# Layer 1 of a four-layer kernel: the token softmax's division moved behind the value products

## The diff under test

The token softmax's exponentials are no longer divided by their sums before the value products; the unnormalised exponentials are multiplied with the values, and the mix (256 columns in place of 512) is multiplied by the reciprocal sums afterwards (`divide`). Subtraction of the maximum and the exponential run by block, and the value products of a block wait only for that block's exponentials. TensorE's F0 waits for the divided mix. The word lists of layer 1 change on TensorE, ScalarE, VectorE and GpSimd.

```diff
@@ -87,7 +87,7 @@
 
 
 ORDER = [
-    "A0 O0 F0 M0 F1 A1 A3 O1 E0 M1 F2 E1 F3 M2 Y E2 V0 V1 M3 E3 M4 F4 E4 V2 V3 M5 E5 F5 E6 V4 V5 M6 E7 M7 V6 V7 "
+    "A0 O0 F0 M0 F1 A1 A3 O1 E0 M1 F2 E1 F3 M2 Y E2 V0 V1 M3 E3 M4 F4 E4 V2 V3 M5 E5 F5 E6 M6 V4 V5 M7 E7 V6 V7 "
     "A2 T0",
     "A0 O0 A1 O1 Y M0 E0 M1 E1 M2 E2 V0 V1 M3 E3 M4 E4 V2 V3 M5 E5 F0 V4 V5 F1 T0 A2",
     "A0 O0 F0 O1 A1 F1 F2 M0 F3 M1 F4 F5 M2 F6 F7 M3 E0 M4 E1 M5 E2 F8 V0 V1 M6 E3 E4 M7 E5 V2 V3 F9 T0 V4 V5 E6 "
@@ -109,20 +109,19 @@
     "stack place store",
 ]
 SCALAR_ORDER = [
-    "A0 F0 high load on E0 middle F2 E1 E2 router E3 scale F4 E4 E5 F5 E6 E7 oz A2 tokens T0",
+    "A0 F0 high load on E0 middle F2 E1 router E2 E3 scale F4 E4 E5 F5 tokens0 E6 tokens1 E7 oz A2 T0",
     "load A0 on high E0 E1 middle E2 E3 E4 E5 F0 oz F1 T0",
     "load A0 F0 on F1 high F2 F3 middle F4 F5 F6 F7 E0 E1 router E2 E3 E4 E5 T0 E6 E7 oz",
     "load A0 on F0 hidden high E0 choice E1 middle E2 E3 E4 E5 oz T0",
 ]
 VECTOR_ORDER = [
-    "O0 M0 F1 rest A3 M1 M2 F3 mix0 gate M3 finish M4 mix1 M5 scores0 stats M6 scores1 softmax_in M7 T0 "
-    "softmax_out",
+    "O0 M0 F1 rest A3 M1 mix0 M2 F3 sums mix1 gate M3 divide stats M4 finish scores0 in0 M5 scores1 in1 M6 M7 T0",
     "stats O0 A1 M0 rest finish M1 M2 M3 M4 M5 F0 F1 T0 A2",
     "stats O0 F0 A1 F1 F2 rest M0 F3 M1 route_in F4 F5 M2 F6 F7 M3 M4 M5 route F8 M6 M7 F9 sum T0 finish A2",
     "stats O0 A1 finish M0 R0 rest M1 M2 chosen M3 M4 M5 F1 T0 A2",
 ]
 GPSIMD_ORDER = [
-    "base values0 x1 lowest values1 products0 products1 rstd norm",
+    "base values0 values1 x1 lowest products0 products1 rstd norm",
     "base rstd norm lowest",
     "base rstd norm lowest",
     "base rstd norm lowest choose",
@@ -353,7 +352,7 @@
                 L.score_ready, L.score_read = sem(q + "score_ready"), sem(q + "score_read")
                 L.value_ready, L.value_read = sem(q + "value_ready"), sem(q + "value_read")
                 L.token, L.att_in, L.att_exp = sem(q + "token"), sem(q + "att_in"), sem(q + "att_exp")
-                L.att_ready, L.xx_ready = sem(q + "att_ready"), sem(q + "xx_ready")
+                L.mix_ready, L.xx_ready = sem(q + "mix_ready"), sem(q + "xx_ready")
                 L.sq2_ready, L.sv2_ready, L.r2_ready = sem(q + "sq2_ready"), sem(q + "sv2_ready"), sem(q + "r2_ready")
             if l in (1, 2):
                 L.gated = sem(q + "gated")
@@ -622,7 +621,7 @@
             def stage_f0(n, p, s, k):
                 if k == 0:
 
-                    pe.wait_ge(L.value_read, 2 * n + 2)
+                    pe.wait_ge(L.mix_ready, n + 1)
                 if k in (1, 2, 3):
 
                     read(pe, L, n, "F", k - 1)
@@ -878,9 +877,9 @@
                     read(act, L, n, "F", k - 2)
                 act.activation(B.sg[:, k % 2, 0:width], tile[:, 0:width], ACT.Silu).then_inc(L.gated, 1)
 
-            def token_exp(m, p, s):
-                act.wait_ge(L.att_in, m + 1)
-                act.activation(B.att[p], B.att[p], ACT.Exp, scale=SCALE).then_inc(L.att_exp, 1)
+            def token_exp(m, p, b):
+                act.wait_ge(L.att_in, 2 * m + b + 1)
+                act.activation(B.att[p][:, b, :], B.att[p][:, b, :], ACT.Exp, scale=SCALE).then_inc(L.att_exp, 1)
 
             def weighted_experts(m, b):
 
@@ -913,7 +912,8 @@
             actions = {
                 "oz": (0, lambda m, p, s: sums_out(m)), "on": (-1, lambda m, p, s: normalised(m)),
                 "load": (4, load), "A0": (2, transposed), "A2": (2, values_spread), "high": (2, high), "middle": (2, middle), "T0": (1, maximum_transposed),
-                "tokens": (2, token_exp), "hidden": (1, choice_hidden), "choice": (1, choice_exp),
+                "tokens0": (2, lambda m, p, s: token_exp(m, p, 0)),
+                "tokens1": (2, lambda m, p, s: token_exp(m, p, 1)), "hidden": (1, choice_hidden), "choice": (1, choice_exp),
                 "scale": (0, lambda m, p, s: gates_scaled(m)), "router": (0 if l == 0 else 1, lambda m, p, s: router_exp(m))}
             for k in range(L.TE):
                 actions[f"E{k}"] = (0, lambda m, p, s, k=k: exponentials(m, k))
@@ -1096,26 +1096,29 @@
                 dve.tensor_reduce(B.att[p][:, b, :], B.prod[b].rearrange("p (a d) -> p a d", d=HD), AX.X, ALU.add)\
                    .then_inc(L.score_read, 1)
 
-            def token_views(p):
-                att = B.att[p].rearrange("p b (h g) -> p (b h) g", g=H)
+            def token_softmax_in(m, p, b):
+                att = B.att[p][:, b, :].rearrange("p (h g) -> p h g", g=H)
+                chain = Chain(dve, L.token, 4, m)
+                chain.i = b
+                dve.wait_ge(L.score_read, 2 * m + b + 1)
+                chain(dve.tensor_reduce(B.am[:, b, :], att, AX.X, ALU.max))
+                dve.tensor_tensor(att, att, B.am[:, b, :].unsqueeze(2).to_broadcast([P, H, H]), ALU.subtract)\
+                   .then_inc(L.att_in, 1)
+
+            def token_sums(m, p):
+                chain = Chain(dve, L.token, 4, m)
+                chain.i = 2
+                dve.wait_ge(L.att_exp, 2 * m + 2)
                 am = B.am[:, :, :].rearrange("p b h -> p (b h)")
-                return att, am, am.unsqueeze(2).to_broadcast([P, BLK * H, H])
-
-            def token_softmax_in(m, p):
-                att, am, spread = token_views(p)
-                chain = Chain(dve, L.token, 3, m)
-                dve.wait_ge(L.score_read, 2 * m + 2)
-                chain(dve.tensor_reduce(am, att, AX.X, ALU.max))
-                dve.tensor_tensor(att, att, spread, ALU.subtract).then_inc(L.att_in, 1)
-
-            def token_softmax_out(m, p):
-                att, am, spread = token_views(p)
-                chain = Chain(dve, L.token, 3, m)
-                chain.i = 1
-                dve.wait_ge(L.att_exp, m + 1)
-                chain(dve.tensor_reduce(am, att, AX.X, ALU.add))
-                chain(dve.reciprocal(am, am))
-                dve.tensor_tensor(att, att, spread, ALU.mult).then_inc(L.att_ready, 1)
+                chain(dve.tensor_reduce(am, B.att[p].rearrange("p b (h g) -> p (b h) g", g=H), AX.X, ALU.add))
+                dve.reciprocal(am, am).then_inc(L.token, 1)
+
+            def token_divide(m, p):
+                mix = B.mix[:, p, :].rearrange("p (x d) -> p x d", d=HD)
+                am = B.am[:, :, :].rearrange("p b h -> p (b h)").unsqueeze(2).to_broadcast([P, BLK * H, HD])
+                dve.wait_ge(L.token, 4 * m + 4)
+                dve.wait_ge(L.value_read, 2 * m + 2)
+                dve.tensor_tensor(mix, mix, am, ALU.mult).then_inc(L.mix_ready, 1)
 
             def token_mix(n, p, b):
                 dve.wait_ge(L.value_ready, PIECES * (2 * n + b) + PIECES)
@@ -1245,8 +1248,8 @@
             if l == 0:
                 actions.update({
                     "scores0": (2, lambda m, p, s: token_scores(m, p, 0)), "scores1": (2, lambda m, p, s: token_scores(m, p, 1)),
-                    "softmax_in": (2, lambda m, p, s: token_softmax_in(m, p)),
-                    "softmax_out": (2, lambda m, p, s: token_softmax_out(m, p)),
+                    "in0": (2, lambda m, p, s: token_softmax_in(m, p, 0)), "in1": (2, lambda m, p, s: token_softmax_in(m, p, 1)),
+                    "sums": (1, lambda m, p, s: token_sums(m, p)), "divide": (1, lambda m, p, s: token_divide(m, p)),
                     "mix0": (1, lambda m, p, s: token_mix(m, p, 0)), "mix1": (1, lambda m, p, s: token_mix(m, p, 1)),
                     "F1": (0, x1), "F3": (0, lambda m, p, s: gate_in(m)), "gate": (0, lambda m, p, s: gate_out(m))})
             if l in (1, 2):
@@ -1346,8 +1349,8 @@
                         pool.tensor_tensor(out, qh, kg, ALU.mult).then_inc(L.score_ready, 1)
 
             def value_products(m, q, *bs):
-                pool.wait_ge(L.att_ready, m + 1)
                 for b in bs:
+                    pool.wait_ge(L.att_exp, 2 * m + b + 1)
                     part = H // PIECES
                     vd = B.tok[:, q, b, 2 * D:3 * D].rearrange("p (d g) -> p d g", d=HD).unsqueeze(1)\
                         .to_broadcast([P, part, HD, H])
```

## The program it belongs to

```python
h = _rmsnorm(x, gamma1)                       # x: (b, 256, 128)
q = (h @ Wq + bq).reshape(b, t, H, HD)        # H = 16, HD = 8
kv = ((h @ Wdown + bdown) @ Wup + bup).reshape(b, t, H, 2 * HD)
k, v = jnp.split(kv, 2, axis=-1)
att = jnp.einsum('bthd,btgd->bthg', q, k) / np.sqrt(HD)
att = jax.nn.softmax(att, axis=-1)            # 16 x 16 per token: the token softmax
out = jnp.einsum('bthg,btgd->bthd', att, v).reshape(b, t, D)
x = x + (out @ Wo + bo)
h2 = _rmsnorm(x, gamma2)
gate = jax.nn.softmax(h2 @ Wg + bg, axis=-1)
combined = jnp.einsum('btd,edf,bte->btf', h2, We, gate)
return x + combined
```

## Where the time went without the edit

| what | value |
|---|---|
| time before, median of 3 runs (lowest, highest) | 3911.24 us (3908.62, 3911.3) |
| the profiled execution's own time | 3908.83 us |
| its span | 3907.0 us |
| PE busy over the span | 3417.6 us (87%) |
| DVE busy over the span | 2729.6 us (70%) |
| ACT busy over the span | 1939.7 us (50%) |
| POOL busy over the span | 1391.1 us (36%) |
| 300 to 900 us (layer 1): PE, DVE, ACT, POOL busy | 483.29, 471.80, 310.93, 493.11 us of 600 |
| 1300 to 1900 us (layer 2): PE, DVE, ACT, POOL busy | 551.36, 396.12, 327.75, 117.80 us of 600 |

### Its profile

The page is one execution under the profiler, slowest core; times in us unless marked ns, Lnnn a source line. Parts: engine busy times, 40 slices in busy tenths (PEclk is TensorE's granted clock), DMA queues, the critical chain, the costliest instruction groups (busy, mean ns, idle before and its releaser), DMA issues. The chain is left out here.

```text
span 3907.0 us, 76939 instructions
## 1 busy us (share of the span) xinstructions
PE 3417.6 (87%) x28932; PEld 2516.9 (64%) x28932; DVE 2729.6 (70%) x5417; ACT 1939.7 (50%) x3201; POOL 1391.1 (36%) x1677
## 2 busy tenths in 40 slices
PE   3788878787879999999899999999999998999998
PEld 1555555455556777776677777777777776777776
DVE  5777777777766666666667667667666666777775
ACT  1555545555445555555444444444444444666665
POOL 8878878888751121211110010110110012222221
PEclk8999999999889999999999999999999999999999
DMA  2111111111112332222111111111111112222221
GB/s 83 41 38 44 46 46 45 39 41 44 46 34 71 90 83 70 66 72 63 46 41 47 42 49 37 34 39 35 34 41 33 33 32 58 74 73 73 74 75 47
DMA packets 369985, 202.99 MB, mean 52 GB/s; under 512 B 26960, under 2 KB 367056, under 8 KB 369488
## 3 DMA queue, kind: packets, MB, share of 16 engines
q1 hardware_dynamic: 347088, 181.29, 16.9%
q10 hardware_dynamic: 22528, 16.79, 1.5%
HBM read 28.10 MB, written 16.78 MB: 11 GB/s over the span
## 5 line engine op out<-in xcount | busy, mean ns | idle before, releaser
L1084 DVE TENSOR_REDUCE nm<-ring 128x4 f32<-128x1024 f32 (+1 forms) x896 | 1089.2, 1219 | 337.5 <-PE ring L507 322.1
L828 ACT ACTIVATE prob<-ring 128x1024 f32<-128x1024 f32 x896 | 909.1, 1031 | 682.6 <-PE ring L507 672.3
L507 PE MATMUL ring<-QS,KS 128*128 128x256 bf16 (+1 forms) x4096 | 591.0, 260 | 74.3 <-DVE acc L1135 29.8
L507 PE MATMUL ring<-KS,QS 126*128 126x256 bf16 x4096 | 608.2, 264 | 51.3 <-DVE nm L1084 20.8
L507 PE MATMUL ring<-xnT,w_even 128*128 128x256 f32 x2176 | 522.9, 387 | 32.4 <-DVE nm L1084 19.2
L507 PE MATMUL ring<-constb_sb 128*128 128x256 bf16 x2048 | 479.1, 275 | 27.1 <-DVE nm L1084 13.4
L507 PEld LDWEIGHTS ring<-QS,KS 128*128 128x128 bf16 x4096 | 354.1, 98 | 223.4 <-issue 73.8
L507 PEld LDWEIGHTS ring<-KS,QS 126*128 126x128 bf16 x4096 | 365.4, 100 | 196.3 <-issue 53.6
L507 PE MATMUL pOZ<-prob,V 128*32 128x256 f32 (+1 forms) x8192 | 482.2, 358 | 2.6 <-ACT prob L828 2.6
L507 PEld LDWEIGHTS ring<-xnT,w_even 128*128 128x128 f32 x2176 | 399.8, 192 | 106.6 <-DVE nm L1084 28.1
L1333 POOL TENSOR_TENSOR parts<-res,parts 128x512 bf16<-128x512 f32 x128 | 148.4, 1159 | 642.7 <-ACT parts L809 642.7
(11 more groups left out here) (176 smaller groups left out, 5253.3 us busy)
## 6 DMA issues: line engine op xcount, KB each, us to landing
QS<-parts SPq DMA_DIRECT2D x1152, 64.0 KB
KS<-parts SPq DMA_DIRECT2D x1152, 64.0 KB
xres<-xo SPq DMA_DIRECT2D x96, 128.0 KB, 1.9
x<-xres ACTq DMA_DIRECT2D x96, 128.0 KB, 2.0
x<-x_dram ACTq DMA_DIRECT2D x32, 128.0 KB, 2.1
QS<-nmT SPq DMA_DIRECT2D x256, 8.0 KB, 1.8
out_dram<-xo SPq DMA_DIRECT2D x32, 128.0 KB, 2.0
w_even<-w_dram SPq DMA_DIRECT2D x4, 505.0 KB, 3.7
```

Source lines behind the costliest of these rows:

```text
L507: return pe.matmul(out, lhsT, rhs, start=start, stop=stop, skip_group_check=loose)
L828: act.activation(B.prob[:, k % PROBS, :], tile[:, :], ACT.Exp, scale=SCALE).then_inc(done, 1)
L1084: dve.tensor_reduce(B.nm[:, b, h0:h0 + heads], tile[:, :].rearrange("p (h k) -> p h k", k=keys), AX.X, ALU.max, negate=True).then_inc(done, 1)
```

## On the chip

Faster: a run takes 3.0% less time than it did.

The kernel after takes 3794.09 us (median of 4 runs, 3789.11 to 3795.04) against 3909.93 us before in the same comparison: a ratio of 0.9704, 95% interval 0.969 to 0.9719, or 115.8 us less. The profiled execution has a span of 3793.2 us.

A forecast was written before the change was run, and what follows sets the result against it. No engine was full; a loop through VectorE's order was taken to bound the step. Saving 2.9 us times about 31 steps is 90 us, cut to about 86 for slower VectorE operations: 3825 us, between 3790 and 3890.

The forecast's parts named there:

- GpSimd's wait goes, and its 28.34 us fit: Layer 1, GpSimd: value products start once a block's exponentials are there, so the wait before them goes; 28.34 us busy fits.
- mix1 and the sums fill the 2.0 us ahead of the gate: Layer 1, VectorE: sums and mix1, put ahead of the gate, fill its 2.0 us idle behind the router's exponentials.
- M3 0.4 us later, M5 2.4 us later, the last maximum near 629.0: VectorE's new order followed with old durations: M3 and M5 later, last maximum ends near 629.0 instead of 631.2.
- O0 held by TensorE's transposes and ScalarE's copy: Step's end: O0 begins near 631.3, held by those two, with three operations moved out of the 3.2 us before it.
- A step of 31.3 us: Layer 1: the step falls from 34.23 to about 31.3 us, a saving of 2.9 us.
- 31 steps of 34.23 us: Layer 1: the 2.9 us saved per step counted about 31 times, 90 us in all.
- The 4 us taken off for a VectorE slowed by GpSimd: VectorE operations run longer while GpSimd is busy, so the saving is cut from 90 to about 86 us.
- The feared way to a slower end: M4 and M5, later, hold ring tiles and TensorE waits; a step 1 us longer gives 3942 us; chance of slower 0.08.

## Looking back

### Why the prediction was right or wrong

The forecast was 3825 us, in a range of 3790 to 3890, and faster; 3794.09 us were measured. Direction and mechanism held in the main, and the saving was sized 31 us too small.

The words used here: O0 is the first word of a step on VectorE, M0 to M7 are its eight row maxima, T0 is TensorE's transposition of the maxima, which a copy by ScalarE and then O0 follow; mix0 and mix1 add up the value products of the two blocks, "the sums" are the sums of the exponentials and their reciprocal, and the gate waits for the router's exponentials.

**The main cause of the measured outcome.** VectorE's last row maximum of a step, for which TensorE stood still 3.0 us ahead of T0, now ends 27.67 us after O0 in place of 30.99, and the step lasts 30.39 us in place of 34.23. VectorE waited 5.5 us ahead of that maximum before and waits 0.9 us now: the sums and mix1 stand where it would otherwise wait for M3, and the division no longer stands in the tail between the last maximum and O0. With the sums and mix1 alone put back behind M3, the kernel took 3857.39 us, 63.3 of the 115.8 us gone; with the division alone put back ahead of the value products, all new orders kept, 3859.59 us, 65.5 gone. These shares are not to be added, for each is taken from the whole; and the division moved alone, in the old orders, took 3907.77 us, which is no gain. What ScalarE's new order (the router's exponentials earlier) and GpSimd's (the second block's value products earlier) are worth by themselves was not measured.

- **"GpSimd's wait goes, and its 28.34 us fit": right.** It is busy for 28.28 us in a step of 30.39. That wait was not the limit: with the division moved alone it fell from 4.0 to 0.24 us a step and the time stayed.
- **"mix1 and the sums fill the 2.0 us ahead of the gate": right, with the wrong wait named.** ScalarE now does the router's exponentials one word earlier. With the sums and mix1 put back, VectorE waited 0.56 us for them and 2.50 us for TensorE's M3, which began 14.18 us after O0. What is filled is the wait for M3.
- **"M3 0.4 us later, M5 2.4 us later, the last maximum near 629.0": mis-sized.** This is the step that failed most. M3 began 0.1 us earlier against O0 (14.17, before 14.30), M5 1.4 us later (20.94, before 19.56), and the last maximum ended at 27.67, where 629.0 - 600.19 = 28.8 was forecast. The rows' durations were added one after the other, but in the timeline they overlap: two maxima of 1.22 us each take 2.34 together, and in the step after, the durations from O0 to the last maximum's end add up to 27.7 us and the waits to 0.9, while 27.67 us passed. Adding is thus 0.9 us too much, most of the 1.1 us by which the maximum was placed too late.
- **"O0 held by TensorE's transposes and ScalarE's copy": right, but the tail was sized too short.** VectorE waits 2.25 us for the copy. So moving three operations out of the tail shortened it by 0.5 us (3.24 to 2.72), where 0.9 was forecast (631.3 - 629.0 = 2.3 us of tail); the rest of the gain came ahead of the last maximum's end. In the kernel after T0 begins 1.3 us behind that maximum without a wait: other work of TensorE and ScalarE sets the step's end now.
- **"A step of 31.3 us": mis-sized, with a slip.** O0 at 631.3 is 31.1 us behind the O0 at 600.19, so the forecast's own positions save 3.1 us a step and not 2.9. The step was 30.39 us: 0.7 us less than 31.1, or 20 us over 28 steps.
- **"31 steps of 34.23 us": mis-sized.** Four of the 28 steps before lasted 36.8 us, because TensorE stayed at half clock for longer in them (0.52 in the 6.5 us behind O0, in the others 0.99 or 1.00). They are gone: 4 x 2.6 = 10 us, which with the 20 us above make 30 of the 31 us. The forecast had no term for the clock, which fell to 0.50 to 0.58 behind the 3 us wait, step after step, and is 1.00 from 300 to 900 us after. Holding it in the kernel before, by twelve matrix products with unused results in place of the wait, gave 6.1 us, since VectorE's tail then set the pace; with the division moved as well it gave 26 us. The Trainium skill, on the page TensorE: Matmul & The Clock Gate, section HAM oscillation — how this bites in real kernels, describes a loop in which the same wait in each pass sends the engine back to half clock, so that each pass starts slow. The trace before agrees: 0.50 for 3.2 us behind the wait.
- **The 4 us taken off for a VectorE slowed by GpSimd: did not come in the steps.** VectorE was busy for 26.74 us a step, before 27.14, with GpSimd as busy in a shorter step. One operation ran long: the first division of a mix lasted 6.79 us in place of 0.43, beside 9.8 us of GpSimd's products without a pause, and ended 0.3 us behind them (77.09 and 76.81). That the one waited for the other is not shown, as later divisions beside the same products take 0.43 us. It accounts for most of the 6.9 us by which the first O0 came later (122.93, before 116.00).
- **The feared way to a slower end, maxima M4 and M5 holding their tiles of the ring of three, so that TensorE waits: did not happen.** TensorE's waits for row maxima, T0's apart, were 21.9 us in 600, before 22.1. One part of the change does cost time, though: with TensorE's old order of words and all else new the kernel took 3778.81 us, 15.3 us less than after.

### What to carry to other kernels

Work of an engine that sets a step's end is best put where that engine waits for another: here the sums and mix1, 3.25 us put ahead of a late tile, cost nothing and gave 63 us. An algebraic move such as dividing behind the products may be worth nothing by itself (0 us here) and 65 us in an order that uses the freedom that it gives; so test it with the order, and undo each part of a combined change alone, since one part (TensorE's order here, 15 us) may work against the rest. When chained durations are added by hand, take start-to-start times from the timeline and look at the granted clock behind every wait.

### What the runs showed of the hardware that was not expected

Behind a wait of 2.95 us TensorE was granted 0.50 of its clock for 3.2 us, and likewise (0.50 to 0.58) in each of the first 26 steps; four times it was granted 0.52 for another 6.5 us. Twelve products whose results are not used, in place of that wait, kept it at 1.00 (in the step looked at; 0.99 over the whole run, before 0.97). The cost did not show at first, since another engine's chain ran beside it: holding the clock gave 6.1 us alone, and 26 us with a VectorE tail shorter by 0.69 us of work, which alone gave nothing.

The first multiplication of the mix by the reciprocal sums lasted 6.06 to 7.17 us in all five kernels that have it, each time between 69.7 and 70.9 us of the span, and 0.42 to 0.43 us (median) over all. The traces do not settle why.
